# Decoder layer: the feed-forward's first product and the gate in three rounded parts, with five weight buffers

**Profile.** The page is one execution under the profiler, slowest core; times in us unless marked ns, Lnnn a source line. Parts: engine busy times, 40 slices in busy tenths (PEclk is TensorE's granted clock), DMA queues, the critical chain, the costliest instruction groups (busy, mean ns, idle before and its releaser), DMA issues. The chain is left out here.

```text
span 1029.8 us, 15300 instructions; the slowest of 8 cores (1022.4 to 1029.8 us)
## 1 busy us (share of the span) xinstructions
PE 927.4 (90%) x6028; PEld 502.6 (49%) x6028; DVE 579.1 (56%) x953; ACT 338.7 (33%) x601; POOL 360.3 (35%) x209
## 2 busy tenths in 40 slices
PE   4999997688888889989999898999899589999997
PEld 3777885555555435444444343443245234444443
DVE  6434203788888447264457877885152396555551
ACT  2232322333333103002555454665603222222220
POOL 3121212455455126302456684668620112111110
PEclk9999998899999988888789898999999878888889
DMA  8011004501000044603654104100083399998001
GB/s 213 27 62 41 21 1 109 199 13 33 24 23 24 32 163 120 166 0 89 158 175 84 42 1 104 22 2 2 1 304 114 116 336 349 339 348 302 1 0 41
DMA packets 30375, 108.18 MB, mean 105 GB/s; under 512 B 7456, under 2 KB 7840, under 8 KB 28256
## 3 DMA queue, kind: packets, MB, share of 16 engines
q1 hardware_dynamic: 30304, 107.21, 33.7%
HBM read 95.53 MB, written 11.67 MB: 104 GB/s over the span
## 5 line engine op out<-in xcount | busy, mean ns | idle before, releaser
L1116 DVE TENSOR_REDUCE c_neg_max<-c_ps_max 128x1 f32<-128x1024 f32 x128 | 150.0, 1215 | 73.6 <-PE c_ps_max L1345 73.2
L1262 ACT ACTIVATE c_pt<-c_ps_s 128x512 f32<-128x512 f32 x256 | 139.2, 595 | 108.4 <-PE c_ps_s L1319 99.3
L1047 POOL TENSOR_TENSOR c_pt_pair<-c_pt 128x2048 f32<-128x2048 f32 x32 | 146.0, 4574 | 45.4 <-ACT c_pt L1262 45.4
L1596 PE MATMUL f_bank<-c_f_xnt,f_w 128*128 128x512 f32 x256 | 134.9, 689 | 12.7 <-DVE f_w L1531 12.7
L1520 DVE SCALAR_TENSOR_TENSOR c_f_tw<-c_f_tw,f_g 128x512 f32<-128x512 f32 (+1 forms) x192 | 108.3, 634 | 0.4
L1319 PE MATMUL c_ps_s<-c_qs,c_ks 100*128 100x512 f32 x256 | 98.4, 460 | 7.6 <-ACT c_pt L1262 5.2
L1596 PEld LDWEIGHTS f_bank<-c_f_xnt,f_w 128*128 128x128 f32 x256 | 56.1, 220 | 88.3 <-issue 83.6
L1563 POOL TENSOR_TENSOR c_f_tw<-c_f_tw 128x768 f32<-128x768 f32 x16 | 34.1, 2134 | 184.8 <-ACT c_f_tw L1573 184.8
L1345 PE MATMUL c_ps_max<-c_ks,c_qs 98*128 98x512 f32 x256 | 81.8, 442 | 6.9 <-DVE c_neg_max L1116 4.6
L1319 PEld LDWEIGHTS c_ps_s<-c_qs,c_ks 100*128 100x128 f32 x256 | 46.3, 200 | 79.6 <-ACT c_pt L1262 56.0
L295 PE MATMUL t_bank<-t_xnt_hi,t_w_hi 128*128 128x512 f32 x192 | 77.0, 401 | 3.6 <-DVE kq L241 2.1
(11 more groups left out here) (176 smaller groups left out, 1369.5 us busy)
## 6 DMA issues: line engine op xcount, KB each, us to landing
c_f_tw<-in_tw SPq DMA_DIRECT2D x16, 3456.0 KB, 31.2
t_stage<-in_wqkv SPq DMA_DIRECT2D x12, 512.0 KB, 3.5
c_ks<-k_hi SPq DMA_DIRECT2D x8, 512.0 KB, 7.9
c_qs<-q_hi SPq DMA_DIRECT2D x16, 256.0 KB, 11.7
t_xin<-in_x SPq DMA_DIRECT2D x4, 512.0 KB, 8.5
a_xs<-in_x SPq DMA_DIRECT2D x8, 256.0 KB, 2.7
a_wo_s<-in_wo SPq DMA_DIRECT2D x8, 256.0 KB, 6.6
ahead<-in_ctx_t SPq DMA_DIRECT2D x1, 2048.0 KB, 13.6
```

The lines of the kernel that those rows point to most:

```text
L1047: pool.tensor_tensor(pt_pair[:, n % 2, :, :], pt[:, (i - 1) % 4, :, :], pt[:, i % 4, :, :], ALU.add).then_inc(pair_set, 1)
L1116: dve.tensor_reduce(neg_max[:, u:u + 1], ps_max[u % 2][:, :, :].rearrange("p t n -> p (t n)"), AX.X, ALU.max, negate=True).then_inc(c_max, 1)
L1262: act.activation(pt[:, i % 4, h, :], ps_s[h % 2][:, :], ACT.Exp, scale=SCALE).then_inc(exp_set, 1)
L1596: i = pe.matmul(bank[4 + GPB * (f % 2) + h][:, :], w[:, f % SPLIT, t * P:(t + 1) * P], xnt[:, t, h * GT:(h + 1) * GT], start=t == 0, stop= ...
```

**Timings so far.**

| what | value |
| --- | --- |
| measured time, median of 3 | 1033.77 us (1032.65 to 1058.94) |
| the profiled execution's own time, and the span of its slowest core | 1031.75 us, 1029.8 us |
| TensorE busy, share of the span | 927.4 us, 90% |
| VectorE, ScalarE, GpSimd busy | 579.1, 338.7, 360.3 us |
| a weight block of the feed-forward (`c_f_tw<-in_tw`) | 3456.0 KB, 16 of them, 31.2 us from issue to landing |
| granted clock of the slowest core over the span | 0.912 |

**Reference program.**

```python
def _L0_ffn_ref(hidden_states, gate_w1, gate_b1, gate_w2, gate_b2, W1, b1, W2, b2, TW1, Tb1, TW2, Tb2):
    x = hidden_states                                    # (b, 1024, 512)
    h = jax.nn.relu(jnp.einsum('bsh,oh->bso', x, gate_w1) + gate_b1)
    g = jnp.einsum('bso,eo->bse', h, gate_w2) + gate_b2
    g = g.mean(axis=1)                                   # eight numbers for a batch element
    mW1 = W1 + jnp.einsum('be,efh->bfh', g, TW1)         # F = 2048, H = 512, E = 8
    mb1 = b1 + g @ Tb1
    mW2 = W2 + jnp.einsum('be,ehf->bhf', g, TW2)
    mb2 = b2 + g @ Tb2
    u = jax.nn.gelu(jnp.einsum('bsh,bfh->bsf', x, mW1) + mb1[:, None, :])
    return jnp.einsum('bsf,bhf->bsh', u, mW2) + mb2[:, None, :]
x = x + _L0_attn_ref(_layernorm(x), ...)
x = x + _L0_xattn_ref(_layernorm(x), ctx_1024, ctx_1024, ...)
x = x + _L0_ffn_ref(_layernorm(x), ...)
```

**Patch.** The tokens that enter the gate and the feed-forward (`xnt`) are kept as a float32r high part, written by ScalarE, and a low part, subtracted by VectorE out of the transposed tile in PSUM. The gate's weights are split alike, by ScalarE and GpSimd. In the feed-forward VectorE's last addition of the first weights stays in the ring's buffer, ScalarE rounds it into `w_hi`, and VectorE subtracts `w_lo` in the middle of the next block's sums. The gate's products and the first product become three float32r matmuls: high by high, high by low, low by high. The second product stays float32. A ring buffer is free again only after its low part is made, and there are five buffers in place of six. Tensors change places in SBUF.

```diff
+        x2_s = sb("x2_s", [P, NG, TT, DIM])
+        qk_f = x2_s[:, 0, :, :]
+        qk_hi = x2_s[:, 1, :, :].bitcast(F32R)
+        with ExitStack() as last:
+            gw_lo = last.enter_context(nc.sbuf_tensor("c_gw_lo", [P, KT, DIM], F32R))
+        gw_s = sb("gw_s", [P, KT, DIM])
...
             normalised(NHALF - 1)
+            pool.wait_ge(gw_hi_set, 1)
+            pool.tensor_tensor(gw_lo[:, :, :], gw_s[:, :, :], gw_hi[:, :, :].bitcast(F32), ALU.subtract).then_inc(gw_set, 1)
...
+            def transposed_lo(tiles):
+                for u in tiles:
+                    dve.wait_ge(xt_set, NG * TT + u + 1)
+                    dve.tensor_tensor(xnt_lo[:, :, u * P:(u + 1) * P],
+                                      bank[2 + u % 2][:, :].rearrange("p (t n) -> p t n", t=KT),
+                                      xnt_hi[:, :, u * P:(u + 1) * P].bitcast(F32), ALU.subtract).then_inc(xt_lo_set, 1)
...
             tokens_normalised(0)
             residual(range(TT, NG * TT))
+            transposed_lo(range(TT))
             tokens_normalised(1)
+            transposed_lo(range(TT, NG * TT))
...
             weighted(NHALF - 1)
+            act.wait_ge(norm_set, NHALF)
+            act.wait_ge(gw_in, 16)
+            act.activation(gw_hi[:, :, :], gw_s[:, :, :], ACT.Copy).then_inc(gw_hi_set, 1)
...
-                    wait(pe, xt_set, NG * TT + u - 1 if u > 1 else 0)
+                    wait(pe, xt_lo_set, u - 1)
...
             def gate_products(g):
-                pe.wait_ge(gw_in, 16)
-                pe.wait_ge(xt_set, (NG + g + 1) * TT)
+                pe.wait_ge(gw_set, 1)
+                pe.wait_ge(xt_lo_set, (g + 1) * TT)
                 for t in range(KT):
                     wait(pe, relu_set, KT * g + t - 1)
                     for k in range(KT):
-                        i = pe.matmul(bank[t % 2][:, :], gw_s[:, k, t * P:(t + 1) * P], xnt_out[:, k, g * QH:(g + 1) * QH],
-                                      start=k == 0, stop=k == KT - 1)
+                        for n, (wp, xp) in enumerate(((0, 0), (0, 1), (1, 0))):
+                            i = pe.matmul(bank[t % 2][:, :], (gw_hi, gw_lo)[wp][:, k, t * P:(t + 1) * P],
+                                          (xnt_hi, xnt_lo)[xp][:, k, g * QH:(g + 1) * QH],
+                                          start=k == 0 and n == 0, stop=k == KT - 1 and n == 2)
                     i.then_inc(gate_mm, 1)
 
...
-        w = sb("w", [P, SPLIT, W])
+        hsum, g_s = sb("hsum", [P, KT]), sb("g", [P, E])
+        w_hi, w_lo = sb("w_hi", [P, SPLIT, W1], F32R), sb("w_lo", [P, SPLIT, W1], F32R)
+        w2 = sb("w2", [P, SPLIT, W - W1])
+        hwide = w2[:, 1:3, :].rearrange("p a (b n) -> p (a b) n", n=P)
         u = sb("u", [P, 2, S])
...
             for f in range(EARLY, FT):
-                wait(sp, sum1_set, SUMS * (f - RING + 1))
+                wait(sp, w_set, f - RING + 1)
                 wait(sp, sum2_set, SUMS * (f - RING + 1))
                 sp.dma_start(tw_s[f % RING][:, :, :], tw[f]).then_inc(tw_in[f % RING], 16)
...
-            def summed(parts, experts):
+            def summed(parts, experts, between=None):
 
 
                 for e in range(experts):
+                    if e == 2 and between is not None:
+                        weights_lo(between)
                     for of, done, first in parts:
                         wait(dve, done, first + e)
                         dve.scalar_tensor_tensor(out=of[:, 0, :], in0=of[:, e + 1, :], scalar=g_s[:, e:e + 1],
                                                  in1=of[:, 0, :], op0=ALU.mult, op1=ALU.add).then_inc(done, 1)
 
+            def weights_lo(f):
+                dve.wait_ge(w_hi_set, f + 1)
+                dve.tensor_tensor(w_lo[:, f % SPLIT, :], tw_s[f % RING][:, 0, 0:W1], w_hi[:, f % SPLIT, :].bitcast(F32),
+                                  ALU.subtract).then_inc(w_set, 1)
+
             def weights(f):
                 dve.wait_ge(tw_in[f % RING], 16 * (f // RING) + 16)
                 of1, of2 = tw_s[f % RING][:, :, 0:W1], tw_s[f % RING][:, :, W1:]
                 both = (of1, sum1_set, SUMS * f), (of2, sum2_set, SUMS * f)
-                summed(both[:1] if f == 0 else both, E - 2)
+                summed(both[:1] if f == 0 else both, E - 2, f - 1 if f > 1 else None)
                 dve.wait_ge(pair_set, f + 1)
                 dve.wait_ge(sum1_set, SUMS * f + E - 2)
-                wait(dve, u_mm, GPB * (f - SPLIT + 1))
-                dve.tensor_tensor(w[:, f % SPLIT, 0:W1], of1[:, 0, :], of1[:, E - 1, :], ALU.add).then_inc(sum1_set, 1)
+                dve.tensor_tensor(of1[:, 0, :], of1[:, 0, :], of1[:, E - 1, :], ALU.add).then_inc(sum1_set, 1)
                 if f == 0:
-                    summed(both[1:], E - 2)
+                    summed(both[1:], E - 2, 0)
                 dve.wait_ge(sum2_set, SUMS * f + E - 2)
                 wait(dve, o_mm, f - SPLIT + 1)
-                dve.tensor_tensor(w[:, f % SPLIT, W1:], of2[:, 0, :], of2[:, E - 1, :], ALU.add).then_inc(sum2_set, 1)
+                dve.tensor_tensor(w2[:, f % SPLIT, :], of2[:, 0, :], of2[:, E - 1, :], ALU.add).then_inc(sum2_set, 1)
 
 
...
             for f in range(1, FT):
                 weights(f)
+            weights_lo(FT - 1)
...
+            def weights_hi(f):
+                act.wait_ge(sum1_set, SUMS * (f + 1))
+                wait(act, u_mm, GPB * (f - SPLIT + 1))
+                act.activation(w_hi[:, f % SPLIT, :], tw_s[f % RING][:, 0, 0:W1], ACT.Copy).then_inc(w_hi_set, 1)
...
             scaled(0)
             scaled(1)
+            weights_hi(0)
             act.wait_ge(b1_set, E)
             for f in range(FT):
+                if f + 1 < FT:
+                    weights_hi(f + 1)
                 wait(act, o_mm, f - 1)
                 for h in range(GPB):
...
+            PARTS = ((0, 0), (0, 1), (1, 0))
+
             def hidden(f):
-                pe.wait_ge(sum1_set, SUMS * (f + 1))
+                pe.wait_ge(w_set, f + 1)
                 wait(pe, u_set, GPB * (f - 1))
                 for h in range(GPB):
                     for t in range(KT):
-                        i = pe.matmul(bank[4 + GPB * (f % 2) + h][:, :], w[:, f % SPLIT, t * P:(t + 1) * P],
-                                      xnt[:, t, h * GT:(h + 1) * GT], start=t == 0, stop=t == KT - 1)
+                        for n, (wp, xp) in enumerate(PARTS):
+                            i = pe.matmul(bank[4 + GPB * (f % 2) + h][:, :], (w_hi, w_lo)[wp][:, f % SPLIT, t * P:(t + 1) * P],
+                                          (xnt_hi, xnt_lo)[xp][:, t, h * GT:(h + 1) * GT],
+                                          start=t == 0 and n == 0, stop=t == KT - 1 and n == 2)
                     i.then_inc(u_mm, 1)
...
-                        i = pe.matmul(bank[k * GPB + h][:, :], w[:, f % SPLIT, W1 + k * P:W1 + (k + 1) * P],
+                        i = pe.matmul(bank[k * GPB + h][:, :], w2[:, f % SPLIT, k * P:(k + 1) * P],
                                       u[:, f % 2, h * GT:(h + 1) * GT], start=f == 0, stop=f == FT - 1)
...
     def last_tensors(ex, name):
-        held = lambda n, shape: ex.enter_context(nc.sbuf_tensor(name + n, shape, F32))
-        xnt, x2t = held("xnt", [P, KT, S]), held("x2t", [P, out_t.shape[0] // P, S])
+        held = lambda n, shape, dt=F32: ex.enter_context(nc.sbuf_tensor(name + n, shape, dt))
+        blocks = lambda *of: [held(f"tw{r}", list(tw.shape[1:])) for r in of]
+        held("low", [P, 6144])
+        xnt_hi, xnt_lo = held("xnt_hi", [P, KT, S], F32R), held("xnt_lo", [P, KT, S], F32R)
+        ring = blocks(0, 1, 2)
         hs = held("hs", [P, S // 512, KT])
         gate = [held(f"gate{n}", [P, *of.shape[1:]]) for n, of in enumerate(gate_from)]
-        blocks = [held(f"tw{r}", list(tw.shape[1:])) for r in range(6)]
-        return xnt, x2t, hs, gate, [blocks[r] for r in (0, 1, 3, 4, 2, 5)]
-
+        held("rest", [P, 256 - sum(int(of.size) // P for of in (hs, *gate))])
+        ring += blocks(3, 4)
+        x2t = held("x2t", [P, out_t.shape[0] // P, S])
+        return xnt_hi, xnt_lo, x2t, hs, gate, ring
 
 
```

More of the change, by code:

```diff
@@ L768, in cross_attention @@
 def cross_attention(nc, x1, mask, ahead, ahead_in, below, bq, bk, bv, q_hi, q_lo, k_hi, k_lo, m_rows, wo, bo, gw1,
-                    gb1, xnt_out, x2t, hs, gate, gate_from, gate_in, tw, early, early_in):
+                    gb1, xnt_hi, xnt_lo, x2t, hs, gate, gate_from, gate_in, tw, early, early_in):
     _, S, DIM = x1.shape
@@ L817, in cross_attention @@
         mbank = [ps_max[u // 2][:, u % 2, :] for u in range(4)]
+        x2_s = sb("x2_s", [P, NG, TT, DIM])
[4 more added lines that the diff above has]
+        gw_s = sb("gw_s", [P, KT, DIM])
+        assert below == 2 * STACKS * HT * S + NTILE * KB * P + 2 * 4 * 512 + KT * DIM
         qs = [sb(f"qs{i}", [P, HT, S], F32R) for i in range(STACKS)]
@@ L820, in cross_attention @@
         vs = sb("vs", [P, NTILE, KB, P])
[L821 to L827, removed]
```

(47 more changed lines are left out.)

**Predicted.** It took TensorE to bound the kernel where the change acts: 35 us saved in the feed-forward, minus 6 us idle at its start, plus 3 us in the gate, gives 32 us, so 1000 us, range 981 to 1013.

**Outcome.** The edit saved 2.4% of the run time.

| | before | after |
| --- | --- | --- |
| median of ten executions | 1032.74 us | 1006.41 us |
| ratio, 95% interval | | 0.9755 (0.9741 to 0.9769) |
| profiled execution, span of its slowest core | 1031.75 us, 1029.8 us | 1004.23 us, 1002.5 us |
| TensorE, VectorE busy on that core | 927.4, 579.1 us | 894.8, 597.8 us |

The kernel became 2.45% faster, 26.3 us by the medians, against 32.7 us forecast (1032.74 to 1000).

What follows compares the result with a forecast made beforehand.

Steps and rivals of the forecast that it cites:

- TensorE bounds the stage and a block falls from 12.6 to about 10.4 us: Feed-forward: TensorE sets the pace; three-part first product cuts its eight products from 8.4 to 5.5 to 6.4 us a block.
- two passes: First product: a float32 product of 128x512 was taken to run as two passes, 1.05 us per product.
- 35 us saved by TensorE, as 201.6 minus 166: Feed-forward, 16 blocks: TensorE's time at 10.4 us a block is 166 us in place of 201.6.
- About 6 us more idle time at the start: Feed-forward start: TensorE waits for sums, then rounding, subtraction and handovers before the first product; about 6 us lost.
- The gate gains 3 us net: Gate: 32 products fall from 27.9 to about 22 us; eight subtractions between transposes return 2 to 3 us.
- The weight DMA, 10.2 us a block, becomes almost as tight as TensorE: Feed-forward: loading a block's 3456 KB at 346 GB/s takes 10.2 us, close to TensorE's 9.7 to 10.6 us.
- VectorE at about 8 us a block, with room to spare: Feed-forward: the added subtraction raises VectorE from 7.3 to about 8 us a block, still under 10.
- The strongest way to no gain, exposed loads in a ring of five and a lower clock: Feed-forward: block stays near 12.3 us, kernel ends at about 1030 us; chance of a result within 2% was 0.08.
- Some upside if the clock rises: Whole kernel: a higher granted clock could add to the 32 us gain; no size given.

**Why the prediction was right, and where its sum was off.**

**Main cause.** The kernel became faster, 1032.74 to 1006.41 us, because TensorE sets the pace of the feed-forward and its first product in three float32r matmuls takes three quarters of what it takes in float32. At the granted clock of 0.81 a block of the feed-forward fell from 12.60 to 10.50 us, with TensorE busy without a gap in both; the 2.10 us are a quarter of the 8.40 us that the first product took of a block before. With the first product alone put back to float32 (on the high parts), and all else of the change left in, the kernel took 1031.87 to 1033.12 us in the executions whose slowest cores had the same lower clock: the gain was gone.

- **TensorE bounds the stage and a block falls from 12.6 to about 10.4 us: held.** Measured 10.50. A float32 product took 8.40/8 = 1.05 us at this clock, and from one float32r matmul to the next it took 0.26 us, a quarter. Counted in such quarters, a block before has 12 float32 products, 48 quarters, and after 24 float32r matmuls and 4 float32 products, 40; 12.60 x 40/48 = 10.50. The Trainium skill says in "FP8 and Floating Point Precision", section "TensorE Precision Notes", that true float32 takes four passes through the array; the trace agrees at this clock, by the 1.05 against 0.26 us. The prediction called it two passes, as a float32 product leaves two records in the trace; its sum used the 1.05 us and does not depend on that. The weight loads of the 24 float32r matmuls leave no mark on the 10.50 us.
- **35 us saved by TensorE, as 201.6 minus 166: mis-sized; it was 26.6 us.** This is the term that failed. TensorE's work from the first product of block 0 to the end was 196.6 us before and 170.0 after, on the slowest core of each profile. Sixteen blocks at 2.10 us less would be 33.6 us. But before, the granted clock rose from 0.81 to 0.97 over the last 35 us, and the last blocks took 10.3 us already: the two steps of 11.13 and 10.30 us in place of 12.60, and a last stretch of 13.90 us in place of 16.97 (8.40 + 4.20 + 4.37), are 6.8 us that the old kernel had and the new one, which ends at 996 us with the clock still at 0.81, does not get. That is nearly all of the 7.0 us between 33.6 and 26.6. The prediction had a row of the last 80 us, with a mean clock of 0.88, and did not ask which blocks were the faster ones. It also added the busy times of two groups, whose records overlap by 0.17 us at each change between them: 201.6 us of what was 196.6. That its 12.6 us a block is nevertheless the block measured at 0.81 is luck, since these overlaps added 5.0 us where the faster last blocks had taken 6.8 away. Why the clock did not rise after the change stays open. The shorter stage hardly explains it: with the gate alone put back to float32, TensorE worked until about 1003 us and its clock was 0.81 to the end, where it had risen by 996 us on the slowest core before the change.
- **About 6 us more idle time at the start: held nearly; it was 4.5 us.** TensorE idles 10.3 instead of 8.8 us ahead of block 0 and 6.9 instead of 3.9 us ahead of block 1, since rounding on ScalarE and the subtraction on VectorE now lie between the sum and the first matmul. When the first product waited for the high part alone, these waits were 9.5 and 5.1 us and the kernel took 1004.30 us: the low part is 2.6 us of the 4.5. The other 1.9 us, which the rounding would account for, were not tried alone.
- **The gate gains 3 us net: held, at 2.5.** The stretch from the gate's first transposes to the gate's mean went from 37.2 to 34.7 us. With the gate alone back in float32 it was 40.35 us: 5.6 us gained by the three parts, 3.1 us given back by the subtractions between the transposes.
- **The weight DMA, 10.2 us a block, becomes almost as tight as TensorE: held by its rate, but it is not the next limit.** It ran full (busy share 1.00 from 860 to 940 us), but with two of the three parts of the first product left a block took 9.46 us, below the time of its load; TensorE then waited for VectorE, which was busy for 99.94 of 100 us. Three of 16 blocks are loaded ahead, so the DMA's rate does not have to be matched until they are used up.
- **VectorE at about 8 us a block, with room to spare: held on the slowest core, fell on the others.** On the core at the lower clock VectorE was busy for 62.92 of 80 us, 8.3 us a block of 10.50. On the cores at the full clock it was busy all the time (40.00 of 40 us from 860 us on, on each of the six) and gave a block each 9.48 us: there GpSimd's addition falls inside VectorE's sums, and eight of them take 5.91 us in place of 4.32. With two parts of the first product left the same happened at the lower clock (5.89 us). So the limit behind TensorE is VectorE at 9.5 us, only 1 us away.
- **The strongest way to no gain, exposed loads in a ring of five and a lower clock: did not come.** The clock did not fall below the 0.81 of before, and on the slowest core TensorE did not wait between blocks; what came of this was that the clock stayed at 0.81 in the last blocks, the 6.8 us above. The kernel with the first product back in float32, with the same five buffers and the same handovers, was no slower than the kernel before.
- **Some upside if the clock rises: not in the time.** On cores that had the full clock in the feed-forward a block of the changed kernel took 9.48 us, but the slowest pair of cores sets the time, and each execution had one at the lower clock.

On the two profiled cores TensorE ended 27.4 us earlier (1023.96 against 996.56 us), and 24.6 of them are accounted for by these stretches. The other 2.8 us the core after was ahead already at the output projection (744.8 against 747.6 us), within the spread with which the cores of one kernel reach it (738.8 to 747.6 us before). What sets a pair's clock in a given execution was not tried.

**What to carry to other kernels.**

Three float32r matmuls with a rounded high and low part cost three quarters of a float32 matmul's TensorE time at the clock of 0.81, and about four fifths at the full clock; that pays where TensorE runs without gaps, if the rounding and the subtraction can go on engines with time to spare and lie off the path between blocks. Size the gain from start-to-start steps of whole blocks at one clock, not from the groups' busy times, and look in the last part of a stage for a clock that has already recovered. Then ask which engine is next: here VectorE at 9.5 us a block behind TensorE at 10.5 leaves about 1 us a block to gain from TensorE.

**What the runs showed of the hardware.**

Two pairs of cores of one die can stand at different granted clocks in the same stage: in the profile after, cores 0 and 1 were at 1.00 with blocks of 9.48 us, and cores 2 and 3 at 0.81 with blocks of 10.50 us. At the full clock a quarter of a float32 product takes 10.30/48 = 0.215 us, but float32r matmuls step every 0.23 us, so three parts gain less than a quarter there: the gate's product stretch fell from 13.8 to 11.0 us, by 20%.

When VectorE's sums and GpSimd's addition meet, one of the two is slowed. Core 7 of the changed kernel, timeline of VectorE and GpSimd in one block; the first line and the third are sums of the same kind:

```profile
880.28 1.13 DVE L1546 SCALAR_TENSOR_TENSOR c_f_tw<-c_f_tw,f_g 128x512 f32<-128x512 f32 x2
881.34 0.68 DVE L1551 TENSOR_TENSOR f_w_lo<-c_f_tw,f_w_hi 128x512 fp32r<-128x512 f32 x1
...
881.95 2.73 DVE L1546 SCALAR_TENSOR_TENSOR c_f_tw<-c_f_tw,f_g 128x512 f32<-128x512 f32 x2
...
882.51 1.88 POOL L1594 TENSOR_TENSOR c_f_tw<-c_f_tw 128x768 f32<-128x768 f32 x1 [7.60 <-ACT c_f_tw L1609]
```

Two sums take 1.13 us, and 2.73 us when GpSimd's addition of 1.88 us begins inside them: 1.6 us more. The Trainium skill says in "SBUF — State Buffer", section "Who interferes with whom", that a VectorE instruction with two inputs in SBUF and a GpSimd instruction that reads SBUF contend for a shared port; this trace agrees, by the 2.73 us. It can also be GpSimd that pays: on core 3 an addition that began at 875.09 us, inside eight sums, took 3.30 us in place of 1.80, and the sums kept their 4.32 us. Neither the clock nor the weight DMA explains the longer sums, since eight took 5.89 us at 0.81 in the kernel with two parts, and 5.91 us on core 0 from 950 us on with the DMA idle (busy share 0.00). That the addition alone makes VectorE the limit at 9.5 us was read from the traces; no run took it away.
